# Six local attention and FFN layers on one core: other cyclic orders of the engines' work, scores in two parts, the result stored in three groups

## The chip, the cores and the metric

The kernel runs on one core of one Trainium2 chip. The metric is the time of one execution in microseconds (us) on the device. The kernel before took 2111.31 us, the median of 3 runs (2110.09 to 2112.6).

## The reference

The input x is 4 batches of 512 tokens of 128 values. Three short stages come first (cross attention, a ternary FFN and a second attention); the change leaves them alone. Then six layers follow, each a local attention and an FFN with residual sums. Cut to what matters:

```python
for i in range(6):                                   # x: 4 x 512 x 128
    x = attn_layer(shift_tokens(x), ...) + x         # 16 heads of 64, windows of 32 tokens
    x = ffn_layer(shift_tokens(x), ...) + x          # layer norm, 128 -> 341 gated, gelu, -> 128

def attn_layer(x, Wqkv, qs, ksc, Wo):
    q, k, v = split(x @ Wqkv)                        # 128 -> 3 x 1024
    q, k = l2norm(q) * qs, l2norm(k) * ksc
    q, k = rotary(q) , rotary(k)                     # two products and a sum of swapped halves
    return local_attention(q, k, v) @ Wo             # own window and the one before it, masked softmax
```

## The kernel before, in words

**Halves.** `local_layers` cuts the work of the six layers into 48 halves: layer l, batch b, u = 0 or 1 for the first or second 256 tokens (`half`, L1053). xT holds x with the 128 values on the partitions. A half has two tiles t of 128 tokens. Its jobs on TensorE (PE), in the order of the data: `project(t, j)` (L1619), 12 of them, j < 4 for queries and keys and j = 4, 5 for values; `turn_qk(t, g)` (L1627), 8 groups of transposes of rotated queries and keys; `score(g2)` (L1630 to L1654), 2; `turn_p(s)` (L1663), 4; `weigh(s)` (L1685), 4, probabilities times values; `turn_o(s)` (L1700), 4; `project_out` (L1710); `turn_mid` (L1719); `turn_xn` (L1727); three products of the first FFN layer (L1733); `second_layer` (L1760).

**The other engines.** ScalarE (ACT) squares each projection (L1462), copies it out of PSUM (`take_raw`, L1468), works out the inverse roots (`norm_roots`, L1484 to L1488), copies the transposes (L1502, L1513, L1520), makes the exponentials (`exps`, L1507), the root of the variance (`variance_root`, L1526), the normalised input (`take_normalised`, L1537) and the gates (L1548). `use_gelu` (L1541) and `use_exp` (L1552) load function tables ahead of their use. VectorE (DVE) sums the squares (`norms`, L1272), scales q and k (`scale`, L1301), takes half of the values (`take_v`, L1311), subtracts the maxima of the scores (`shift`, L1318 and L1321), divides (`take_o`, L1329 and L1332), adds the residual (`add_attention`, L1348), makes `statistics` (L1355) and `normalise` (L1372 to L1379), `hidden` (L1392) and `add_ffn` (L1405), which ends the half. GpSimd (POOL) rotates one tile after the other in six instructions (`rotate`, L1220 to L1228); once in a layer it makes tables (L1208). SyncE (SP) loads weights and moves values into shifted places (L1161).

**The order.** Each engine runs one written list, `work`, over and over. `run(k, job)` in step s does the job for half s - k, so several halves are under way at once. `all_halves` (L1106) unrolls the first 8 steps, loops five times over 8 steps, and then runs the steps past the last half, in which jobs whose half doesn't exist are left out. An engine never passes an instruction that waits. PE's products go through three PSUM banks in turn (`RING`, L971); before it writes one, PE waits until the product that last had the bank is taken out (`ring_free`, L1092). ACT's list counts its steps one behind PE's.

**The end.** When the last xT is written (L1405), PE transposes it back in 16 tiles (L1815, L1816), DVE adds each tile to x_sb (L1450), four tiles of PSUM being in use, and then `store` (L1819) sends all of x_sb to memory with one DMA (L1824) in a block of its own.

## Time and profile before

| what | before |
|---|---|
| median of 3 runs | 2111.31 us |
| profiled execution, its own time | 2111.59 us |
| its span, first to last instruction | 2109.4 us |
| mean granted TensorE clock | 0.962 |
| PE busy | 1891.3 us (90%) |
| PE weight loads | 1281.3 us (61%) |
| POOL busy | 1525.3 us (72%) |
| ACT busy | 1472.5 us (70%) |
| DVE busy | 1395.7 us (66%) |
| first projection of the local layers | 260.6 us |
| last `add_ffn` ends | 2099.85 us |

The first 260 us belong to the stages that the change leaves alone. The span is 2.2 us shorter than the profiled execution's own time; what lies around it is taken as fixed.

### The profile page before, as it was taken

The page shows a single profiled execution, that of the slowest core. Times are in us where ns is not written, and L with a number is a line of the kernel's source. Part 1 is how long each engine was busy: PE and PEld are TensorE (multiplying, and loading weights), DVE is VectorE, ACT ScalarE, POOL GpSimd, SP SyncE. Part 2 cuts the span into 40 slices and gives each one's busy share as a digit, 9 for nine tenths or more (in the row PEclk, how much of TensorE's full clock was granted, in tenths as well). Part 3 has the DMA queues.
Part 4 walks back from the last instruction along what each step waited for, and adds up shares of the span by engine and source line. Part 5 has one row for each costly group of instructions (what it writes and reads, how often), then busy time and mean ns, then how long its engine had stood idle before and what let it go on. Part 6 is the DMA issues. An engine that isn't in the chain of part 4 may idle for free. (4 is left out here: it accounts for less than half of the span.)

```text
span 2109.4 us, 81580 instructions
## 1 busy us (share of the span) xinstructions
PE 1891.3 (90%) x32022; PEld 1281.3 (61%) x32022; DVE 1395.7 (66%) x3031; ACT 1472.5 (70%) x2923; POOL 1525.3 (72%) x795
## 2 busy tenths in 40 slices
PE   7998547899999998999999999999999999999985
PEld 4666324566666665666666666666666656666663
DVE  3588535677767776766776677767677666677653
ACT  4567468777767776777777777767777767777742
POOL 1389658777877877877777778778777778777730
PEclk8899579999999999999999999999999999999997
DMA  3500001011112111021111121011211101111110
GB/s 93 163 1 1 4 27 30 20 33 31 33 28 83 31 33 29 23 73 38 33 31 34 28 82 31 22 32 31 68 43 33 31 21 33 50 33 28 33 31 21
DMA packets 50223, 80.36 MB, mean 38 GB/s; under 512 B 13179, under 2 KB 35501, under 8 KB 49069
## 3 DMA queue, kind: packets, MB, share of 16 engines
q1 hardware_dynamic: 49149, 73.94, 12.6%
q8 instruction: 269, 4.41, 0.9%
q10 hardware_dynamic: 528, 1.05, 0.2%
q14 instruction: 117, 0.96, 0.1%
q0 software_dynamic: 160, 0.00, 0.0%
HBM read 23.48 MB, written 3.57 MB: 13 GB/s over the span
## 5 line engine op out<-in xcount | busy, mean ns | idle before, releaser
L1220 POOL TENSOR_TENSOR rot<-raw,tab 128x1024 f32<-128x1024 f32 x192 | 452.9, 2359 | 373.2 <-DVE raw L1301 212.2
L1619 PE MATMUL ps_l<-wqkv,xT 128*128 (+1 forms) x1152 | 596.9, 622 | 47.3 <-ACT raw L1468 12.7
L1222 POOL TENSOR_TENSOR raw<-raw,tab 128x1024 f32<-128x1024 f32 x192 | 452.5, 2357 | 15.1
L1272 DVE TENSOR_REDUCE ps_l<-sq 128x8 f32<-128x512 f32 x384 | 260.2, 688 | 96.7 <-ACT sq L1462 96.7
L1462 ACT ACTIVATE sq<-ps_l 128x512 f32<-128x512 f32 x384 | 230.1, 599 | 130.5 <-PE ps_l L1619 128.9
L1619 PEld LDWEIGHTS ps_l<-wqkv,xT 128*128 128x128 f32 x1152 | 191.0, 192 | 186.9 <-issue 106.8
L1627 PE MATMUL ps_l<-ident,rot 128*128 128x128 f32 x1536 | 229.1, 277 | 19.0 <-POOL rot L1228 9.0
L1513 ACT ACTIVATE prT_l<-ps_l 128x512 f32<-128x512 f32 x192 | 114.8, 598 | 181.1 <-PE ps_l L1663 181.1
L1301 DVE TENSOR_TENSOR raw<-raw,ps_l 128x1024 f32<-128x1024 f32 x192 | 232.3, 1210 | 0.3
L1227 POOL TENSOR_TENSOR rot<-rot,raw 128x1024 f32<-128x1024 f32 x96 | 226.0, 2354 | 7.5
L1468 ACT ACTIVATE raw<-ps_l 128x512 f32<-128x512 f32 x384 | 225.9, 603 | 7.7 <-POOL rot L1228 7.7
L1627 PEld LDWEIGHTS ps_l<-ident,rot 128*128 128x128 f32 x1536 | 178.3, 143 | 79.4 <-issue 44.3
L1228 POOL TENSOR_TENSOR rot<-rot,raw 128x1024 f32<-128x1024 f32 x96 | 226.0, 2354 | 0.0
L1685 PE MATMUL ps_l<-v_l,prT_l 64*32 64x65 f32 x6144 | 173.6, 226 | 13.5 <-issue 11.3
L1685 PE MATMUL ps_l<-vs,prT_l 64*32 64x65 f32 x6144 | 168.7, 226 | 12.8 <-issue 12.8
L1710 PE MATMUL ps_l<-oT,lwo 128*128 128x256 f32 x768 | 175.5, 382 | 2.3 <-ACT oT L1520 2.3
L1710 PEld LDWEIGHTS ps_l<-oT,lwo 128*128 128x128 f32 x768 | 146.8, 191 | 42.4 <-issue 21.5
L1318 DVE TENSOR_REDUCE mx_l<-ps_l 128x8 f32<-128x512 f32 x192 | 131.0, 682 | 62.6 <-PE ps_l L1650 62.5
L1685 PEld LDWEIGHTS ps_l<-v_l,prT_l 64*32 64x32 f32 x6144 | 136.3, 106 | 51.3 <-issue 50.6
L1650 PEld LDWEIGHTS ps_l<-kT_l,qT 64*32 64x32 f32 x12288 | 128.2, 105 | 60.6 <-issue 60.2
L1520 ACT ACTIVATE oT<-ps_l 128x512 f32<-128x512 f32 x192 | 114.6, 597 | 71.4 <-PE ps_l L1701 68.1
L1332 DVE TENSOR_TENSOR o_l<-ps_l,den_l 128x512 f32<-128x512 f32 x192 | 132.8, 691 | 45.0 <-PE ps_l L1701 41.3
(227 smaller groups left out, 3525.1 us busy)
## 6 DMA issues: line engine op xcount, KB each, us to landing
vs<-v_l SPq DMA_DIRECT2D x48, 390.0 KB, 3.8
vs<-v_l SPq DMA_DIRECT2D x120, 130.0 KB, 3.4
vs<-v_l SPq DMA_DIRECT2D x48, 260.0 KB, 3.2
wqkv<-in_wqkv SPq DMA_DIRECT2D x6, 1536.0 KB, 8.3
lwo<-in_lwo SPq DMA_DIRECT2D x48, 64.0 KB
vw_flat<-vw_rows SPq DMA_DIRECT2D x4, 616.0 KB
vw<-vw_flat SPq DMA_DIRECT2D x4, 576.0 KB, 4.2
lw<-in_w SPq DMA_DIRECT2D x6, 341.0 KB
```

Of the source, the lines that this page charges most:

```text
L1220: pool.tensor_tensor(w, r, tab[:, u, 2 * k, t:t + 1, :].broadcast_to([P, HEADS, DH]), ALU.mult).then_inc(rot_step, 1)
L1222: pool.tensor_tensor(r, r, tab[:, u, 2 * k + 1, t:t + 1, :].broadcast_to([P, HEADS, DH]), ALU.mult).then_inc(rot_step, 1)
L1227: pool.tensor_tensor(w[:, :, 0, :], w[:, :, 0, :], r[:, :, 1, :], ALU.add)
L1228: pool.tensor_tensor(w[:, :, 1, :], w[:, :, 1, :], r[:, :, 0, :], ALU.add).then_inc(rotated, 1)
L1272: dve.tensor_reduce(n2[:, t, 8 * j:8 * j + 8], sq[:, i % NSQ, :].rearrange("p (h d) -> p h d", d=DH), X_AXIS, ALU.add).then_inc(n2_done, 1)
L1301: dve.tensor_tensor(r, r, inverse, ALU.mult).then_inc(scaled, 1)
L1462: act.activation(sq[:, i % NSQ, :], ring("project", t, j), ACT.Square).then_inc(sq_ready, 1)
L1468: act.activation(raw[:, t, j * BANK:(j + 1) * BANK], ring("project", t, j), ACT.Copy).then_inc(raw_out, 1)
L1619: pe.matmul(ring("project", t, j), xT[:, b, c0:c0 + P], w, start=True, stop=True).then_inc(proj_made if j < 4 else values_projected[t], 1)
L1627: last = pe.transpose(ring("qk", t, g)[:, c * P:(c + 1) * P], rot[:, t, (4 * g + c) * P:(4 * g + c + 1) * P], ident[:, :])
L1685: last = pe.matmul(ps[WIN * g:WIN * g + WIN, PB_O + xy, j * DV:(j + 1) * DV], prT[rows, s % 2, j, WIN * g:WIN * g + WIN], places[xy][g][ro ...
L1710: last = pe.matmul(ring("project_out")[:, 0:HALF], wo[:, c, :], oT[:, c, :], start=(c == 0), stop=(c == PAIRS - 1))
```

## The change

`score` is cut into two parts of four heads each: part 0 waits, writes the mask into both banks and does half of the products, part 1 does the other half and signals. The waits are the same. The result goes out in three groups: tiles 0 to 7, 8 to 13, and 14 to 15. The first two are transposed by PE inside `turn_xn` of the last half, into the banks of the scores and of the attention's output, and added by DVE behind `normalise` of the last half; only the last group comes after the last `add_ffn`. SP sends each group with a DMA of its own, and `store` is gone. The cyclic orders of PE, DVE and ACT, and with them the ring, are other ones; DVE's list now reaches over 5 halves instead of 4. POOL's and SP's loops stay.

```diff
-def local_layers(nc, x_sb, ident, shared, a):
+def local_layers(nc, x_sb, ident, shared, a, out):
...
+        RING = [("project", 1, 2), ("xn",), ("project", 1, 3), ("p", 3), ("o", 2), ("gates_0_1",),
+                ("gate_2_value_0",), ("project", 0, 0), ("values_1_2",), ("project", 0, 1), ("o", 3),
+                ("project", 0, 2), ("qk", 0, 0), ("project_out",), ("p", 0), ("project", 0, 3), ("project", 1, 4),
+                ("project", 0, 4), ("project", 1, 5), ("p", 1), ("qk", 0, 1), ("second_layer",), ("o", 0),
+                ("qk", 0, 2), ("qk", 0, 3), ("p", 2), ("project", 0, 5), ("qk", 1, 0), ("qk", 1, 1), ("qk", 1, 2),
+                ("project", 1, 0), ("qk", 1, 3), ("mid",), ("o", 1), ("project", 1, 1)]
...
+        OUT = ((0, 8, 0), (8, 6, 2), (14, 2, 0))
...
+            for g, (n0, k, _) in enumerate(OUT):
+                sp.wait_ge(f_done, g + 1)
+                sp.dma_start(out.rearrange("b (i p) d -> p (b i) d", p=P)[:, n0:n0 + k, :], x_sb[:, n0:n0 + k, :]).then_inc(stored, 16)
+            sp.wait_ge(stored, 16 * len(OUT))
...
+            def add_layers(g):
+                n0, k, bank = OUT[g]
+                dve.wait_ge(f_turned, g + 1)
+                x = x_sb[:, n0:n0 + k, :].rearrange("p n (w d) -> p n w d", w=2)
+                y = ps[:, bank:bank + 2, 0:k * DH].rearrange("p w (n d) -> p n w d", n=k)
+                dve.tensor_tensor(x, x, y, ALU.add).then_inc(f_done, 1)
...
                 last.then_inc(xn_ready, 1)
+                if isinstance(h, int) and h == HALVES - 1:
+                    add_layers(0)
+                    add_layers(1)
...
-            def score(l, b, u, g2):
+            def score(l, b, u, g2, part):
...
-                for j in range(QUAD):
+                for j in range(2 * part, 2 * part + 2):
...
-                last.then_inc(scores, 2)
+                if part == 1:
+                    last.then_inc(scores, 2)
...
+            def turn_result(g):
+                n0, k, bank = OUT[g]
+                pe.wait_ge(x_new, 4 * B + 2 * (HALVES - 2 * B) + n0 + k)
+                if g == 0:
+                    pe.wait_ge(shifted, STEPS * HALVES)
+                elif g == 1:
+                    pe.wait_ge(o_out, STEPS * HALVES)
+                else:
+                    pe.wait_ge(f_done, 1)
+                for i in range(k):
+                    b, t = divmod(n0 + i, NT)
+                    pe.transpose(ps[:, bank, i * DH:(i + 1) * DH], xT[0:DH, b, t * P:(t + 1) * P], ident[0:DH, 0:DH])
+                    last = pe.transpose(ps[:, bank + 1, i * DH:(i + 1) * DH], xT[DH:P, b, t * P + 1:(t + 1) * P + 1], ident[DH:P, DH:P])
+                last.then_inc(f_turned, 1)
...
             def turn_xn(l, b, u):
                 h = half(l, b, u)
+                if isinstance(h, int) and h == HALVES - 1:
+                    turn_result(0)
+                    turn_result(1)
...
-            all_halves(dve, 4, work)
+            all_halves(dve, 5, work)
...
+            turn_result(2)
```

The new order of PE, whole:

```python
run(1, project, 1, 2); run(2, score, 0, 0); run(4, turn_xn); run(1, project, 1, 3); run(2, score, 0, 1);
run(3, turn_p, 3); run(3, turn_o, 2); run(4, gates_0_1); run(3, weigh, 3); run(4, gate_2_value_0);
run(0, project, 0, 0); run(2, score, 1, 0); run(4, values_1_2); run(0, project, 0, 1); run(3, turn_o, 3);
run(2, score, 1, 1); run(0, project, 0, 2); run(1, turn_qk, 0, 0); run(3, project_out); run(2, turn_p, 0);
run(0, project, 0, 3); run(1, project, 1, 4); run(2, weigh, 0); run(1, project, 0, 4); run(1, project, 1, 5);
run(2, turn_p, 1); run(1, turn_qk, 0, 1); run(4, second_layer); run(2, turn_o, 0); run(1, turn_qk, 0, 2);
run(2, weigh, 1); run(1, turn_qk, 0, 3); run(2, turn_p, 2); run(1, project, 0, 5); run(1, turn_qk, 1, 0);
run(1, turn_qk, 1, 1); run(1, turn_qk, 1, 2); run(0, project, 1, 0); run(1, turn_qk, 1, 3); run(3, turn_mid);
run(2, weigh, 2); run(2, turn_o, 1); run(0, project, 1, 1)
```

The new order of DVE:

```python
run(1, scale, 0, 0); run(1, scale, 0, 1); run(2, take_v, 0, 5); run(3, take_o, 1); run(4, statistics);
run(1, norms, 1, 0); run(3, take_o, 2); run(4, normalise); run(1, norms, 1, 1); run(1, norms, 1, 2);
run(1, norms, 1, 3); run(1, norms_ready, 1); run(2, shift, 0); run(2, shift, 1); run(1, inverse_norms, 1);
run(3, take_o, 3); run(4, hidden, 0); run(1, scale, 1, 0); run(4, hidden, 1); run(4, hidden, 2);
run(0, norms, 0, 0); run(0, norms, 0, 1); run(1, scale, 1, 1); run(0, norms, 0, 2); run(3, add_attention);
run(2, shift, 2); run(0, norms, 0, 3); run(0, norms_ready, 0); run(2, take_o, 0); run(1, take_v, 0, 4);
run(0, inverse_norms, 0); run(2, shift, 3); run(4, add_ffn)
```

The new order of ACT:

```python
run(3, exps, 0); run(1, square, 0, 2); run(1, take_raw, 0, 2); run(2, take_qk, 0, 0); run(3, take_p, 0);
run(3, exps, 1); run(1, square, 0, 3); run(1, take_raw, 0, 3); run(2, take_v, 1, 4); run(1, norm_roots, 0);
run(2, take_v, 1, 5); run(3, take_p, 1); run(2, take_qk, 0, 1); run(3, exps, 2); run(3, take_oT, 0);
run(2, take_qk, 0, 2); run(2, take_qk, 0, 3); run(3, take_p, 2); run(3, exps, 3); run(2, take_qk, 1, 0);
run(2, take_qk, 1, 1); run(2, take_qk, 1, 2); run(1, square, 1, 0); run(1, take_raw, 1, 0);
run(2, take_qk, 1, 3); run(3, take_oT, 1); run(4, variance_root); run(1, square, 1, 1); run(1, take_raw, 1, 1);
run(1, square, 1, 2); run(1, take_raw, 1, 2); run(4, take_normalised); run(1, square, 1, 3);
run(1, take_raw, 1, 3); run(3, take_p, 3); run(3, take_oT, 2); run(1, norm_roots, 1); run(1, use_gelu);
run(4, gates, 0); run(4, gates, 1); run(4, gates, 2); run(0, square, 0, 0); run(0, take_raw, 0, 0);
run(0, square, 0, 1); run(0, take_raw, 0, 1); run(3, take_oT, 3); run(4, use_exp)
```

## Rows read from the trace of the kernel before

**Rows 1.** The page: busy time by engine; instruction packets, MB, share.

```profile
PE 1891.3 (90%) x32022; PEld 1281.3 (61%) x32022; DVE 1395.7 (66%) x3031; ACT 1472.5 (70%) x2923; POOL 1525.3 (72%) x795
...
q8 instruction: 269, 4.41, 0.9%
```

**Rows 2.** Stretches: us; busy PE, PEld, DVE, ACT, POOL; clock; DMA.

```profile
873.70:1166.40 292.70, 275.13 (x5138) 186.91 (x5136) 204.26 (x417) 214.43 (x430) 228.56 (x105) 1.00 0.14 39
...
1161.75:1175.80 14.05, 12.97 (x423) 9.08 (x423) 9.21 (x18) 9.68 (x20) 13.10 (x6) 1.00 0.13 32
...
425.80:1994.40 1568.60, 1482.82 (x27608) 1006.74 (x27607) 1097.67 (x2237) 1151.77 (x2301) 1227.59 (x557) 1.00 0.14 38
```

**Rows 3.** Who PE waited for in that layer: us in total, times, longest.

```profile
PE ps_l L1685 <- issue: 4.1, 4, 1.1
PE ps_l L1619 <- issue: 2.8, 1, 2.8
PE ps_l L1650 <- issue: 2.5, 2, 1.9
PE ps_l L1719 <- DVE xmid L1348: 2.4, 8, 0.3
PE ps_l L1663 <- issue: 1.5, 1, 1.5
```

**Rows 4.** Timeline of PE in one step: start, us, operation, [idle before].

```profile
1951.32 0.41 PE L1719 MATMUL ps_l<-ident,xmid 128*128 128x128 f32 x2 [0.29 <-DVE xmid L1348]
1951.57 4.00 PE L1619 MATMUL ps_l<-wqkv,xT 128*128 x8
1955.40 0.38 PE L1727 MATMUL ps_l<-ident,xn_l 128*128 128x128 f32 x2
```

**Rows 5.** Timeline: a transpose on PE, PE's next work, ACT's copy of it.

```profile
1137.00 0.66 PE L1663 MATMUL ps_l<-ident,pr_l 128*128 128x128 f32 x4
...
1137.49 0.60 PE L1627 MATMUL ps_l<-ident,rot 128*128 128x128 f32 x4
...
1137.77 0.60 ACT L1513 ACTIVATE prT_l<-ps_l 128x512 f32<-128x512 f32 x1 [1.21 <-PE ps_l L1663]
```

**Rows 6.** Timeline of POOL: first rotation of halves 0, 4, 47, and the last.

```profile
280.81 2.35 POOL L1220 TENSOR_TENSOR rot<-raw,tab 128x1024 f32<-128x1024 f32 x1 [16.97 <-DVE raw L1301]
...
425.77 2.37 POOL L1220 TENSOR_TENSOR rot<-raw,tab 128x1024 f32<-128x1024 f32 x1 [2.94 <-PE ps_l L1627]
...
1994.37 2.36 POOL L1220 TENSOR_TENSOR rot<-raw,tab 128x1024 f32<-128x1024 f32 x1 [3.87 <-PE ps_l L1627]
...
2026.13 2.36 POOL L1228 TENSOR_TENSOR rot<-rot,raw 128x1024 f32<-128x1024 f32 x1
```

**Rows 7.** Timeline of ACT at the start of the local layers.

```profile
266.63 1.28 ACT L1541 ACT_TABLE_LOAD   x1
...
275.45 1.28 ACT L1484 ACT_TABLE_LOAD   x1
```

**Rows 8.** Timeline of PE in the last 30 us.

```profile
2079.59 5.38 PE L1710 MATMUL ps_l<-oT,lwo 128*128 128x256 f32 x16 [0.78 <-ACT oT L1520]
...
2089.50 0.41 PE L1727 MATMUL ps_l<-ident,xn_l 128*128 128x128 f32 x2 [3.06 <-DVE xn_l L1379]
2090.67 5.49 PE L1733 MATMUL ps_l<-xc,lw 128*128 128x256 f32 x12 [0.76 <-ACT xc L1537]
```

**Rows 9.** Timeline of DVE and SP at the end.

```profile
2098.85 1.00 DVE L1405 SCALAR_TENSOR_TENSOR xT<-ps_l,lb,xmid 64x256 f32<-64x256 f32 x2 [1.72 <-PE ps_l L1760]
...
2100.22 3.25 DVE L1450 TENSOR_TENSOR x_sb<-x_sb,ps_l 128x128 f32<-128x128 f32 x16 [0.37 <-PE ps_l L1816]
...
2103.96 0.40 SPq L1824 DMA_DIRECT2D out<-x_sb  x1
```

**Rows 10.** DMA issues: KB, us to landing: the result, and a small load.

```profile
out<-x_sb SPq DMA_DIRECT2D x1, 1024.0 KB, 5.1
...
ident<-in_ident SPq DMA_DIRECT2D x1, 64.0 KB, 1.8
```

More of the change, by code:

```diff
@@ L1409, in work @@
                 run = at_half(halves)
+                run(1, scale, 0, 0)
+                run(1, scale, 0, 1)
+                run(2, take_v, 0, 5)
+                run(3, take_o, 1)
+                run(4, statistics)
+                run(1, norms, 1, 0)
+                run(3, take_o, 2)
+                run(4, normalise)
+                run(1, norms, 1, 1)
+                run(1, norms, 1, 2)
+                run(1, norms, 1, 3)
                 run(1, norms_ready, 1)
+                run(2, shift, 0)
@@ L1764, in work @@
                 run = at_half(halves)
-                run(2, project, 0, 5)
-                run(1, project, 1, 0)
+                run(1, project, 1, 2)
+                run(2, score, 0, 0)
                 run(4, turn_xn)
-                run(3, weigh, 1)
-                run(3, turn_o, 0)
-                run(2, turn_qk, 0, 2)
-                run(2, turn_qk, 0, 3)
+                run(1, project, 1, 3)
+                run(2, score, 0, 1)
+                run(3, turn_p, 3)
+                run(3, turn_o, 2)
@@ L1797, in work @@
-                run(3, turn_o, 3)
-                run(0, project, 0, 2)
-                run(0, project, 0, 3)
-                run(3, project_out)
-                run(2, turn_p, 2)
-                run(1, turn_qk, 0, 1)
+                run(0, project, 0, 1)
+                run(3, turn_o, 3)
+                run(2, score, 1, 1)
+                run(0, project, 0, 2)
+                run(1, turn_qk, 0, 0)
+                run(3, project_out)
+                run(2, turn_p, 0)
+                run(0, project, 0, 3)
@@ new lines, in work @@
+                run(1, project, 1, 4)
+                run(2, weigh, 0)
+                run(1, project, 0, 4)
+                run(1, project, 1, 5)
+                run(2, turn_p, 1)
+                run(1, turn_qk, 0, 1)
+                run(4, second_layer)
+                run(2, turn_o, 0)
+                run(1, turn_qk, 0, 2)
+                run(2, weigh, 1)
+                run(1, turn_qk, 0, 3)
+                run(2, turn_p, 2)
+                run(1, project, 0, 5)
+                run(1, turn_qk, 1, 0)
```

193 lines of the change are left out of this document (72 added, 121 removed).

## The prediction

> **What bounds the kernel now.** I read the page first. PE is busy for 1891 us of the span, POOL for 1525, DVE and ACT for less [rows 1]. Next, the stretches. From POOL's first rotation of half 4 at 425.8 us to that of half 47 at 1994.4 us [rows 6] the pipeline is full: 43 halves in 1568.6 us, a **pitch** of 36.48 us, of which PE is busy for 1482.8 / 43 = 34.5 us and idle for 2.0 [rows 2]. POOL is busy for 28.5 us a half, ACT for 26.8, DVE for 25.5, so PE sets the pitch, and only its idle 2.0 us can go. Then the waits of PE in one layer: 17.6 us idle in 8 halves, and 10.9 us of it stand in four rows as "issue", where PE waited for nothing that the profile shows; the data wait that comes back in every half is 0.3 us for xmid [rows 3]. So about 1.4 us a half is issue and 0.7 us is data.
>
> The span splits at POOL's rotations: **start** to 425.8; **43 pitches**, 1568.6; half 47's rotation, 1994.4 to 2028.5, 34.1; from there to the end of the last `add_ffn` at 2099.85, the **drain**, 71.4; and the **result**, 9.5. Together 2109.4. The profiled execution took 2.2 us more, and the median is 0.3 us under that.
>
> **The issue idle.** PE's queue of instructions has 269 packets for 2 x 32022 records of products and weight loads [rows 1], 238 records each. On average PE gets through (5138 + 5136) / 292.7 = 35 records a us; in the dense stretch, two scores and three `weigh`, it gets through (423 + 423) / 14.05 = 60 [rows 2]. The idle stands before L1685 and L1650, the products with the most instructions per us (4.1 and 2.5 us of the 10.9), up to 1.9 us at once [rows 3]. I read it as PE running ahead of its instructions. The old list has a score (130 products in the records), `weigh`, a score, `weigh`, `weigh` within 14 us. The new list cuts the scores into four pieces with other work between; counting its jobs, the densest 14 us hold some 365 products, 730 records, 52 a us. I take half of the issue idle as gone: **-0.7** us a half. The ends are 0 and -1.1, since the idle of 2.8 us once in a layer before L1619 [rows 3], at the loop's turn, stays in any case.
>
> The Trainium skill (Runtime: NRT & Kernel Launch, Instruction fetch mechanics) says that blocks of 256 instructions are fetched while the current one runs, and that the pace of issue hides this. By that rule the term is 0; it is a rival below. The packet size agrees with it (238 records each).
>
> **The split itself.** No instruction is added but the second part's set-up; two more changes of operands a score. Bounds 0 and +0.3 us a half; I take **+0.1**.
>
> **Data waits in the new orders.** PE's work a half is the same, so I went along the new list and looked at each product that waits for its bank or its data. A copy by ACT costs 0.28 us from PE's next start to ACT's, and 0.60 us [rows 5]; the whole way, transposes, ACT's copy, next product, took 1.17 us in the tail [rows 8]. Most places have 1.3 us of PE work or more for it. Tight are: `project(1, 2)` behind `turn_o(1)` with one projection of 0.96 us [rows 4] between them, about 0.1 short; `turn_qk(1, 2)` behind DVE's `take_v(0, 5)`, 0.1 short; `second_layer` behind `take_v(1, 5)`, 0 to 0.3; `project(1, 4)` behind `add_attention`, like the 0.29 us of before [rows 4]. The norm is the longest: before, `turn_xn` comes 4.1 us after `turn_mid`, with four projections between and no idle [rows 4]. In the new list `weigh(2)`, `turn_o(1)`, two projections and a part of a score lie between, 4.7 us by my count, but ACT's `variance_root` now stands behind the copy of `turn_o(1)`, and DVE's `normalise` behind `take_o(2)`, both of which wait for that same `turn_o(1)`. The chain then takes 4.2 to 5 us. All together 0.6 to 1.4 us against 0.7 now; I take 0.9, **+0.2**. POOL has 34 - 28.5 us to spare: its tile 0 starts after `scale(0, 0)`, its tile 1 after `scale(1, 0)`, half a step apart. SP's moves of values have over half a step before `weigh(0)`. DVE over 5 halves costs nothing by itself.
>
> The new pitch is 36.48 - 0.7 + 0.1 + 0.2 = 36.1 (36.08). 43 of them make **1552**, 16 less.
>
> **The start.** Before the first rotation at 280.8 ACT loads the gelu table (1.28 us) and so has to load two more, one at L1484 and one like it at L1486 [rows 7]. In the new list `use_gelu` stands for half s - 1, behind the first roots: 3 x 1.28 = 3.8 us go. The third projection no longer waits for a bank, about 2 us. So the first rotation is at 275. From there to half 4's, before took 145 us; POOL alone needs 4 x 28.5 = 114. The reloads come back in steps 2 to 4, but rotations stand closer in the new list. I take 135, so half 4's first rotation is at **410**, 16 earlier; ends 390 and 420.
>
> **The drain.** Half 47 no longer has `weigh` for steps 1 to 3 behind the norm and the FFN of half 46: `project_out` now comes before `second_layer` of the half ahead, and only `turn_p(3)`, `turn_o(2)`, `weigh(3)` stay behind its `turn_xn`. From the end of the last rotation: 5.2 us to the end of step 48 (four `turn_qk`, `turn_mid`, `weigh`, `turn_o`); step 49 has 19.3 us of PE work and 3.7 of waits, half for the norm; step 50 has 10.5 of work and 8.5 of waits (two norms at about 3 us each, as the 3.06 [rows 8], the rest gates and copies); from the last `turn_xn` to the end of `add_ffn` 2099.85 - 2089.50 = 10.4, as before [rows 8, 9]. Sum 57.6. `project_out` took 5.38 us there [rows 8], about 1.9 more than I put, and I add 1.5 for issue: **61**, 10.4 less. Ends 57 and 69.
>
> **The result.** 9.5 us before: 16 tiles, 3.25 us of DVE, then 5.1 us of landing [rows 9, 10]. Now two tiles are left: 0.4 for transposes, 0.4 for the sum, 0.5 to the DMA's issue, a landing between 1.8 and 5.1 us (64 KB and 1024 KB [rows 10]; it has 128 KB), I take 2.6, and 0.3 of end: **4.2**, 5.3 less. The other 14 tiles: PE's 28 transposes stand ahead of the last `turn_xn`, in its wait of 3.06; DVE's two sums, at most 14 x 0.2 = 2.8 us, stand behind `normalise`, beside 5.49 us of products [rows 8]. Without that cover they would cost up to 3 us each. Two more DMAs are under way meanwhile, and nothing queues behind them on SP.
>
> **Sum.** 410 + 1552 + 34.1 + 61 + 4.2 = 2061.3 in the span; with 2.2 - 0.3 around it **2063 us**, against 2111.3.
>
> **The rivals.**
> - Issue idle stays (27%). For it: the skill's rule, and PE still has the same number of instructions. Against: where it stands [rows 3]. Pitch 36.8, 43 x 0.7 = 30 more: 2093.
> - The ends give little (15%). The change is said to lay a half over fewer steps, yet `project(0, 0)` to `second_layer` is 4.5 steps of the new list and was 3.9: in the steady part a half takes longer. If the drain follows that and the start stays at 36 us a half, both lose about 10: 2084.
> - Slower (10%). The norm's chain, `turn_mid`, DVE, ACT behind the copy of `turn_o(1)`, `normalise`, `turn_xn`, sets the pitch: each late `turn_xn` also holds the score's second part. It decides from a pitch of 36.1 + 48 / 43 = 37.2. At 6 us for the chain against 4.7 and issue unchanged the pitch is about 37.6: 2063 + 43 x 1.5 = 2128. Against it: 4.1 us sufficed before with no idle [rows 4].
> - A balance of longer pitch and shorter ends, within 0.2%: 3%.
>
> **The numbers.** My forecast has 45%. A measurement of this kernel can tell about 0.2%, 4 us, from no change. Faster: 45 + 27 + 15 = 87%; same 3%; slower 10%. The range runs from 2038 (all issue idle that can go, start at 390, drain 57) to 2100 (issue stays and the data waits are at their upper end); the slower case is left out.
>
> **What would show it.** Right: pitch between rotations of halves 4 and 47 near 36.1, PE's issue rows in a layer halved, first rotation near 275, last `add_ffn` some 61 us after the last rotation, one DMA of 128 KB at the end. Wrong: issue rows as before; a new row of `turn_xn` waiting for xn by over 0.5 us in each half; or a drain of 70 us.

## The result and the profile after

The changed kernel takes **2014.34 us** (median of 4 runs, 2007.62 to 2015.41) against 2111.53 of the kernel before on the same chip: ratio 0.9533, 95% interval 0.9511 to 0.9555, or 97 us less. The prediction had 2063 with a range of 2038 to 2100. The sign was right; the size was half of what came, and the time lies below the range.

The profiled execution took 2015.22 us, with a span of 2013.4. The page after: busy time by engine (share of the span, count), and PE's instruction packets (count, MB, share).

```profile
PE 1873.9 (93%) x31919; PEld 1279.2 (64%) x32022; DVE 1400.1 (70%) x3018; ACT 1456.3 (72%) x2920; POOL 1525.5 (76%) x795
...
q8 instruction: 269, 4.41, 1.0%
```

The work is that of [rows 1], and the number of packets too. Stretches of the kernel after: us; busy PE, PEld, DVE, ACT, POOL; granted clock; DMA share; GB/s. The first is the full pipeline (POOL's first rotation of half 4 to that of half 47), the second one turn of the layer loop, the third five steady steps inside it.

```profile
410.59:1915.71 1505.12, 1472.01 (x27523) 1005.99 (x27608) 1101.96 (x2237) 1141.93 (x2301) 1227.53 (x556) 0.99 0.14 39
830.40:1111.60 281.20, 274.11 (x5122) 187.33 (x5136) 205.01 (x416) 212.59 (x428) 228.63 (x105) 0.99 0.15 41
898.00:1068.00 170.00, 169.45 (x3200) 116.02 (x3208) 127.92 (x260) 132.04 (x268) 140.31 (x61) 1.00 0.16 46
```

The 43 pitches take 1505.1 us, 35.00 each, against 1568.6 and 36.48 [rows 2]. In the steady steps PE is busy for 169.45 of 170 us, 34.0 us a half: there PE is the bound, and almost no idle is left to take away. What lies between 34.0 and 35.0 is nearly all at the loop's turn, the branch back to the start of its body, which is taken four times (the body runs five times). PE's waits in that turn of the loop (us in total, times, longest), all of them:

```profile
PE ps_l L1631 <- issue: 2.6, 1, 2.6
PE ps_l L1639 <- DVE v_l L1316: 2.2, 1, 2.2
PE ps_l L1663 <- issue: 0.8, 1, 0.8
PE ps_l L1714 <- issue: 0.6, 1, 0.6
```

In [rows 3] the like list began with 4.1 and 2.5 us of issue in front of `weigh` and of a score, and had xmid eight times. All that is gone, and every line here stands once in eight halves.

The other marks. POOL's timeline after, with the first rotations of halves 0, 4 and 47 and the last one, as [rows 6]:

```profile
277.43 2.35 POOL L1225 TENSOR_TENSOR rot<-raw,tab 128x1024 f32<-128x1024 f32 x1 [11.19 <-DVE raw L1306]
...
410.59 2.37 POOL L1225 TENSOR_TENSOR rot<-raw,tab 128x1024 f32<-128x1024 f32 x1 [1.49 <-DVE raw L1306]
...
1915.71 2.37 POOL L1225 TENSOR_TENSOR rot<-raw,tab 128x1024 f32<-128x1024 f32 x1 [2.50 <-DVE raw L1306]
...
1944.89 2.38 POOL L1233 TENSOR_TENSOR rot<-rot,raw 128x1024 f32<-128x1024 f32 x1
```

DVE's timeline at the end, as [rows 9]:

```profile
1997.06 2.08 DVE L1377 TENSOR_TENSOR x_sb<-x_sb,ps_l 128x1024 f32<-128x1024 f32 x2
...
2009.17 1.00 DVE L1421 SCALAR_TENSOR_TENSOR xT<-ps_l,lb,xmid 64x256 f32<-64x256 f32 x2 [3.02 <-PE ps_l L1793]
2010.74 0.42 DVE L1377 TENSOR_TENSOR x_sb<-x_sb,ps_l 128x256 f32<-128x256 f32 x1 [0.57 <-PE ps_l L1749]
```

PE's timeline there, as [rows 8]:

```profile
1997.20 0.69 PE L1760 MATMUL ps_l<-ident,xn_l 128*128 128x128 f32 x2 [2.32 <-DVE xn_l L1392]
1998.65 3.78 PE L1766 MATMUL ps_l<-xc,lw 128*128 128x256 f32 x8 [0.76 <-ACT xc L1549]
```

The DMA issues of the result (KB, us to landing), as [rows 10]:

```profile
out<-x_sb SPq DMA_DIRECT2D x1, 512.0 KB, 3.3
out<-x_sb SPq DMA_DIRECT2D x1, 384.0 KB, 3.7
out<-x_sb SPq DMA_DIRECT2D x1, 128.0 KB, 1.8
```

Read as the prediction cut the span: half 4's first rotation at 410.6 (425.8 before); 43 pitches 1505.1 (1568.6); half 47's rotation 31.6 (34.1); from there to the end of the last `add_ffn` at 2010.17, the drain, 62.9 (71.4); the result 3.2 (9.6). The differences are 15.2, 63.5, 2.5, 8.5 and 6.4, together 96. The two early sums of DVE, 2.08 us, and PE's 28 transposes stand inside waits, and the last DMA lands in 1.8 us.

### The profile page after: what moved, and what is told of

It is laid out like the page before. It is cut to its first block and busy times, and to the rows that moved or that the text cites. A ratio compares the mean times of both kernels' runs of the same rounds, so it can differ in the third digit from the quotient of the medians.

```text
span 2013.4 us, 81419 instructions
## 1 busy us (share of the span) xinstructions
PE 1873.9 (93%) x31919; PEld 1279.2 (64%) x32022; DVE 1400.1 (70%) x3018; ACT 1456.3 (72%) x2920; POOL 1525.5 (76%) x795
## 3 DMA queue, kind: packets, MB, share of 16 engines
q1 hardware_dynamic: 49181, 73.95, 13.2%
## 5 line engine op out<-in xcount | busy, mean ns | idle before, releaser
L1663 PEld LDWEIGHTS ps_l<-kT_l,qT 64*32 64x32 f32 x12288 | 135.6, 106 | 94.9 <-issue 94.9
L1699 PEld LDWEIGHTS ps_l<-v_l,prT_l 64*32 64x32 f32 x6144 | 134.5, 105 | 70.1 <-issue 70.1
L1663 PE MATMUL ps_l<-kT_l,qT 64*32 64x64 f32 x12288 | 168.6, 226 | 6.3 <-issue 6.3
L1699 PE MATMUL ps_l<-v_l,prT_l 64*32 64x65 f32 x6144 | 166.1, 225 | 2.0 <-ACT prT_l L1525 1.9
L1766 PE MATMUL ps_l<-xc,lw 128*128 128x256 f32 (+1 forms) x576 | 159.5, 401 | 3.7 <-ACT gate L1560 2.9
L1699 PE MATMUL ps_l<-vs,prT_l 64*32 64x65 f32 x6144 | 161.3, 225 | 0.2 <-issue 0.2
L1724 PEld LDWEIGHTS ps_l<-oT,lwo 128*128 128x128 f32 x768 | 142.2, 190 | 18.5 <-ACT oT L1532 1.0
```

The costliest lines, as they stand in the source:

```text
L1663: last = pe.matmul(ps[WIN * g:WIN * g + WIN, PB_S + par, c:c + 64], qT[rows, u, 4 * g2 + j, WIN * w:WIN * w + WIN], kT[rows, u, 4 * g2 + j ...
L1699: last = pe.matmul(ps[WIN * g:WIN * g + WIN, PB_O + xy, j * DV:(j + 1) * DV], prT[rows, s % 2, j, WIN * g:WIN * g + WIN], places[xy][g][ro ...
L1724: last = pe.matmul(ring("project_out")[:, 0:HALF], wo[:, c, :], oT[:, c, :], start=(c == 0), stop=(c == PAIRS - 1))
```

## The experiments

For each run the same stretch was added up from the trace: PE's idle between POOL's first rotations of halves 4 and 47, divided by 43 and sorted by what ended it. "Turn" is the part of the issue idle in pieces over 1.8 us, which stand at the loop's turn but for one of 1.87 us in each of two kernels in the old order (before, and before written out). Idle pieces too small for a releaser make up what is missing to the pitch (0.03 to 0.22 us). The traces of before and of the first place record two mask products more in each half (27607 products before, 27521 to 27523 in the pitches of the others of this table), though the kernels execute the same ones: that puts 0.14 us of before under PE busy which elsewhere is among the small pieces.

| kernel | median, us | ratio to before | pitch | PE busy | issue (of it turn) | data |
|---|---|---|---|---|---|---|
| before | 2111.5 | 1 | 36.48 | 34.48 | 1.36 (0.29) | 0.59 |
| after | 2014.3 | 0.9533 | 35.00 | 34.23 | 0.44 (0.28) | 0.21 |
| joined at the second place | 2059.4 | 0.9771 | 35.94 | 34.09 | 0.74 (0.31) | 0.94 |
| joined at the first place | 2040.2 | 0.9657 | 35.58 | 34.33 | 0.73 (0.31) | 0.49 |
| before, scores in two parts | 2120.3 | 1.0052 | 36.70 | 34.95 | 0.76 (0.25) | 0.77 |
| after, written out | 1981.4 | 0.9392 | 34.22 | 34.02 | 0.08 (0) | 0 |
| before, written out | 2087.1 | 0.9892 | 35.69 | 34.15 | 1.14 (0.04) | 0.20 |

**1. The split undone, in the new order.** Both parts of a score stand together where the second one was.

```diff
-run(2, score, 0, 0)
 run(4, turn_xn); run(1, project, 1, 3)
+run(2, score, 0, 0)
 run(2, score, 0, 1)
...
-run(2, score, 1, 0)
 run(4, values_1_2); run(0, project, 0, 1); run(3, turn_o, 3)
+run(2, score, 1, 0)
 run(2, score, 1, 1)
```

> The new kernel with both parts of each score side by side again, at the place of the second part; nothing else. Theory A (instructions run out over some 14 us: the stretch counts, not the single score): that stretch holds about as many products as before the edit, so 2012 to 2024 us and at most 0.3 us of issue idle a half. Theory B (a burst counts: 130 products of one score at once empty the supply): 0.7 to 1.1 us of issue idle a half come back, 2044 to 2062 us. Theory C (the idle went because the new order leaves every copy its time, and the split has nothing to do with it): 2010 to 2018 us, and no issue idle.

2059.41 us, ratio 0.9771 (0.9740 to 0.9803). PE's waits in 700 to 1000 us:

```profile
PE ps_l L1760 <- DVE xn_l L1392: 6.4, 8, 1.0
PE ps_l L1663 <- issue: 3.7, 4, 1.4
```

The time is in the range of theory B, but for another reason: of the two things that came back the larger is not issue idle. `turn_xn` waits 0.8 us in each half for the norm, since the score's first part had covered it. Against this place the split is worth 45 us, more than half of it as a cover. It has a price too: a whole score takes PE 1.41 us here from its first product to the next job, a part 0.79 after, so that two scores in four parts cost 0.3 us a half more.

**2. The other place.** Both parts where the first one was.

```diff
 run(2, score, 0, 0)
+run(2, score, 0, 1)
 run(4, turn_xn); run(1, project, 1, 3)
-run(2, score, 0, 1)
...
 run(2, score, 1, 0)
+run(2, score, 1, 1)
 run(4, values_1_2); run(0, project, 0, 1); run(3, turn_o, 3)
-run(2, score, 1, 1)
```

> The new kernel with both parts of each score side by side at the place of the first part. In the run with them at the second part's place the pitch was 35.94 against 35.00, of which 0.73 us were a data wait (turn_xn for xn, 0.77 to 1.0 us a half) and 0.30 issue. Theory A (the first part of a score is the work that covers the norm's chain ahead of turn_xn; a whole score there covers it as well): the wait of turn_xn is gone, the pitch is 35.2 to 35.5, the time 2020 to 2035 us. Theory B (a whole score at once is bad wherever it stands, since it empties PE's supply of instructions): issue idle as in that run or more, 2045 to 2065 us.

2040.15 us, ratio 0.9657 (0.9624 to 0.9690). PE's waits in 700 to 1000 us:

```profile
PE ps_l L1663 <- issue: 4.1, 7, 1.0
...
PE ps_l L1766 <- ACT raw L1480: 2.4, 8, 0.3
```

The wait for the norm is gone and another one, of 0.3 us a half in front of the gates, has come: with the second part no longer ahead of the gates, they are early. Theory A had the wait right and theory B the issue idle, 0.73 us a half; the time lies between their two ranges. Neither of the two places tried for a joined score is without a wait; its two parts cover two waits. Against the better place the split is worth 26 us.

**3. The split alone, in the old order,** with one short job between the parts.

```diff
-run(2, score, 0); run(1, project, 1, 3)
+run(2, score, 0, 0); run(1, project, 1, 3); run(2, score, 0, 1)
...
-run(2, score, 1); run(2, turn_p, 0)
+run(2, score, 1, 0); run(2, turn_p, 0); run(2, score, 1, 1)
```

> The kernel before, with its old orders, and each score in two parts with one short job between them (a projection, a transpose of probabilities). Theory A: the 14 us stretch is as dense as it was, so the issue idle of 1.4 us a half stays and the time is 2105 to 2118 us. Theory B: no more bursts of a whole score, the issue idle goes, 2050 to 2080 us. Theory C: the orders are the old ones, 2105 to 2118 us.

2120.3 us, ratio 1.0052 (1.0034 to 1.0069): 0.5% slower. No theory had this: the issue idle is not the 1.4 us of theory A, and the time is not that of theory B. Issue idle fell by 0.6 us a half, near the 0.7 of the prediction, but the time did not follow: data waits rose by 0.18, small pieces by 0.17, and the busy time by 0.47, of which 0.31 are the products of the scores (3.23 us a half for 2.92), as in 1. One data wait in front of a score's mask, in one layer:

```profile
PE ps_l L1643 <- DVE pr_l L1321: 2.7, 7, 1.1
```

**4. The three groups alone, in the old order** (`add_layers`, `turn_result` and the three DMAs as in the change, in the places where half 47 has `normalise` and `turn_xn`).

> The kernel before with the result in three groups alone, old orders, scores whole. My sum gave 5.3 us for this part: the tail after the last add_ffn falls from 9.5 to 3.2 us as in the new kernel, 2104 to 2107 us. Rival: the earlier transposes and sums delay the last norm or the gates, the gain is under 2 us, 2109 to 2112 us.

2100.67 us, ratio 0.9956 (0.9941 to 0.9970), 9.7 us less than before in the same batch (2110.32). From the end of the last `add_ffn` to the end it takes 3.1 us, against 9.6: 6.5 us of the 9.7 are the result's own, near what was expected of it; the other 3 us, by which the time lies below the expected range, are within the spread of the runs.

**5. use_gelu in its old place.**

```diff
-run(1, use_gelu)
+run(0, use_gelu)
```

> The new kernel with use_gelu run for the current half, as the kernel before does, so that the gelu table is loaded in step 0 ahead of the first inverse roots. I put 3 x 1.28 = 3.8 us of the start down to that. Theory: the first rotation 3 to 4 us later and the time 2016 to 2019 us. Rival: POOL's next rotations hide it, first rotation later but the one of half 4 where it was, 2012 to 2016 us.

2019.98 us, ratio 0.9557 (0.9525 to 0.9590), 5.6 us over the changed kernel. From the first local projection to the first rotation it takes 17.9 us, against 14.4 after and 20.2 before: 3.5 us more, near the 3.8 of three table loads of 1.28 us [rows 7]. It is not hidden: half 4's first rotation comes at 419.2 us for 410.6.

**6. The loop over the layers written out,** for PE, DVE and ACT.

```diff
-with eng.Fori(1, L) as l:
-    for p in range(2 * B):
-        work([(l + s // (2 * B), s // 2 % B, s % 2) for s in range(p, p - deep, -1)])
-for s in range(HALVES, HALVES + deep - 1):
+for s in range(2 * B, HALVES + deep - 1):
     work(known(s))
```

> The new kernel with the loop over layers 1 to 5 of PE, DVE and ACT written out, so that they never branch back. In the new kernel a step takes 34.03 us, but the one at the loop's turn about 42.6, four to five times. Theory (the turn itself costs it: the engines wait for their first instructions behind a branch): each turn falls to about 34 us, 5 x 8.6 = 43 us less, 1968 to 1980 us. Rival (the layer's change costs it: tables of POOL, loads of weights): nothing goes, 2008 to 2018 us.

1981.44 us, ratio 0.9392 (0.9369 to 0.9414), faster than both kernels. All that is left in 830 to 1112 us:

```profile
PE ps_l L1660 <- issue: 0.6, 2, 0.3
```

The branches back cost the changed kernel 33 us. The trace of after has four that are taken, at 796.7, 1080.0, 1360.1 and 1642.2 us, and a fifth at 1921.0, behind which the loop is left. So a turn costs 8.2 us. The expectation had 8.6 a turn, near that, but five turns, and so 43 us. In the pitches, 15 of the 33 us are issue idle, 9 are waits for data, and 9 are PE's own products, which took longer. The granted clock accounts for these. In the kernel after it stood at 0.50, the lower of its two levels (1.2 GHz), in five stretches, 20.4 us in all, and fell each time during an idle of PE of 2.0 us or more or within 1.4 us behind one; in the written-out kernel it stayed at 1.00 (2.4 GHz) from the first to the last pitch. One such stretch after, and the whole pipeline of the written-out kernel, in the columns of [rows 2]:

```profile
802.30:809.10 6.80, 5.67 (x136) 3.42 (x136) 1.54 (x4) 2.53 (x5) 1.94 (x1) 0.50 0.01 2
411.27:1882.77 1471.50, 1462.98 (x27523) 1002.25 (x27608) 1100.62 (x2237) 1137.64 (x2301) 1227.25 (x556) 1.00 0.15 40
```

The same edit on PE alone, and on DVE alone:

> The changed kernel, with the loop over the layers written out on PE alone; DVE and ACT still turn theirs 5 times. All three written out gave 1981 us, 33 less than the changed kernel. Theory A (the turn costs PE's own idle, 2.6 + 0.8 + 0.6 us in front of a projection, a score and turn_o): that part goes, DVE's wait of 2.2 us for v_l stays, so 5 x 4 to 6 = 20 to 30 us of the 33 go and the time is 1989 (1983 to 1995). Theory B (DVE's turn sets the pace, and PE's idle behind it is covered once DVE is late): the time falls by under 12 us, 2002 to 2014.

> The changed kernel, with the loop over the layers written out on DVE alone; PE and ACT still turn theirs 5 times. Theory A (PE's own turn costs most): only DVE's wait of 2.2 us a turn goes, 5 x 2.2 = 11 us, so 2003 (2000 to 2007), and PE's issue idle of 2.6 us in front of a projection stays. Theory B (DVE's turn is the one that sets the pace): 20 us or more go, 1981 to 1994.

PE alone gives 1994.82 us (0.9465, 0.9424 to 0.9507), DVE alone 2000.22 (0.9472, 0.9434 to 0.9510). The first takes 20 us away and leaves PE's wait of 2.3 us a turn for DVE's v_l; the second takes 14 away and leaves 3.6 us of PE's issue idle. Theory A has both times. 20 and 14 make the 33, so neither engine's turn hides behind the other.

**7. The old order written out.**

> The kernel before, with the loop over the layers written out on PE, DVE and ACT, as in the run with the changed kernel written out. The loop is turned 5 times in 43 halves; in the changed kernel its turns cost 8.6 us each, and writing it out took 33 us away and left 0.08 us of issue idle a half. Theory A (most of PE's issue idle of before is made by dense stretches of the list, and only 0.29 us a half of it by the turn): the pitch falls from 36.48 to 35.6 to 35.9 us, PE keeps 0.9 to 1.1 us of issue idle a half in front of the scores, and the time is 2111 - 30 = 2081 (2070 to 2090). Theory B (the turn makes PE run short of instructions for a long while behind it, so all issue idle hangs on the loop): issue idle falls to 0.1 a half, the pitch to 35.0, and the time to 2111 - 65 = 2046 (2035 to 2060).

2087.05 us, ratio 0.9892 (0.9854 to 0.9930). Theory A holds: 1.14 us of issue idle a half stay without any turn. PE's waits in 873.7 to 1166.4 us, the stretch of [rows 3]:

```profile
PE ps_l L1682 <- issue: 4.7, 4, 1.4
PE ps_l L1647 <- issue: 3.8, 3, 1.3
PE ps_l L1716 <- DVE xmid L1345: 1.5, 8, 0.2
PE ps_l L1624 <- issue: 1.4, 2, 0.7
```

So both orders have a turn, and most of what tells them apart is the issue idle, the larger part of it in front of `weigh` and of the scores: 1.14 us a half against 0.08, of 1.47 between the two written-out pitches.

**8. More instructions, in a dense or a sparse place.** Four jobs a half of 40 waits each on a semaphore that has long been reached: behind each part of a score, or all behind `project_out`.

```diff
+def idle_waits(l, b, u):
+    for _ in range(40):
+        pe.wait_ge(set_done, SET)
```

> The new kernel with 40 extra waits on a semaphore that has long been reached behind each of the four score parts: 160 instructions a half more in PE's queue, no work for the array, in the dense stretch. Theory A (issue idle is a supply of instructions that runs out in the dense stretch; 730 records in 14 us become 890): 0.7 to 1.5 us of issue idle a half, 2045 to 2085 us. Rival (issue idle has nothing to do with the number of instructions): under 0.3 us a half, 2010 to 2028 us.

> The control of the run before: the same 160 waits a half behind project_out, where PE has 16 long products in 3.5 us. If the density of the stretch counts, most of it is hidden: 2012 to 2030 us. If each extra instruction costs its time wherever it stands, the same time as with the waits in the dense stretch, within 8 us.

2626.66 us (1.242) and 2351.07 (1.1133). The waits cost time of their own wherever they stand, 13.2 and 7.0 us a half for 160 of them, so the pair does not isolate how PE is fed, and no theory of either run had its time. The page counts 85362 instructions in either against 81419: 3943 more, about half of the 160 x 48 = 7680 waits, so two waits share an instruction. That is 80 instructions for 7.0 us, 0.09 us each, in the better case.

**9. Density put back, without the turn.** First two parts of scores went next to `weigh(3)` in the written-out changed kernel:

```diff
-run(2, score, 0, 1)
 run(3, turn_p, 3); run(3, turn_o, 2); run(4, gates_0_1)
+run(2, score, 0, 1)
 run(3, weigh, 3)
+run(2, score, 1, 0)
 run(4, gate_2_value_0); run(0, project, 0, 0)
-run(2, score, 1, 0)
```

> The changed kernel with the loop written out on all three engines (1981 us, pitch 34.22, issue idle 0.08 us a half, none for data), and in PE's list two parts of scores moved next to weigh(3), one right ahead of it and one right behind: 192 small products in about 3 us. The same jobs, products and waits as there, so only the density differs, and no turn of the loop. Theory A (PE's idle called issue comes from dense stretches of small products, when a stretch of 10 us holds more than about 57 records a us): issue idle comes back, 0.3 to 0.6 us a half in front of a score or weigh, pitch 34.5 to 34.9, time 1981 + 43 x 0.3 to 0.6 = 1994 to 2007. Theory B (it comes from the loop and from scores placed behind late data, density has no part in it): issue idle stays under 0.15 a half and the time within 1977 to 1990, unless a wait for data comes up that the trace names (a score's bank, or exps of the step ahead).

2136.06 us (1.015, 1.0125 to 1.0175). Issue idle did come back, 0.50 us a half, but the trace names a bank's wait that costs four times as much: 2 us in each half in front of the mask of `score(1, 0)`.

```profile
PE ps_l L1652 <- DVE pr_l L1323: 15.6, 8, 2.6
PE ps_l L1696 <- issue: 3.4, 3, 1.3
```

So each move was made by itself: `score(0, 1)` alone next to `weigh(3)`, and `weigh(3)` alone next to `score(1, 0)`.

> The changed kernel written out (1981 us, pitch 34.22, issue idle 0.08 a half), with one part of a score, score(0, 1), moved three places down to right ahead of weigh(3); score(1, 0) stays in its place, so that its bank is free as before (that bank's wait of 2 us a half spoiled the run before). Theory A (dense stretches make the issue idle): 0.1 to 0.4 us a half of it come back, time 1985 to 1999. Theory B (density has no part; the idle comes where PE has been held up for data shortly before): with no wait for data the issue idle stays under 0.15 and the time is 1977 to 1986.

> The changed kernel written out, with weigh(3) moved two places down to right ahead of score(1, 0). Theory A (dense stretches make the issue idle): 0.1 to 0.4 us a half of it come back. Theory B: it stays under 0.15 us. DVE's take_o(3) stands behind weigh(3) and ahead of turn_o(3), which is now 3.1 us of products away; a wait for data there, 0 to 0.5 us a half, would show as a row of turn_o waiting for DVE's o_l or of a bank. Time by theory A 1985 to 2010, by theory B 1977 to 1990 (with that wait up to 2003).

The first took 2029.16 us (0.9612, 0.9582 to 0.9641), above both expected ranges, with 0.50 us of issue idle a half and 0.59 for data; the second 1978.12 (0.9366, 0.9329 to 0.9403), with 0.11 and none. Its interval overlaps that of 6, so it is no better. PE's waits of the first in 420 to 1900 us:

```profile
PE ps_l L1763 <- ACT raw L1477: 16.1, 41, 0.4
PE ps_l L1696 <- issue: 15.7, 13, 1.5
PE ps_l L1652 <- DVE pr_l L1323: 8.4, 29, 0.3
PE ps_l L1660 <- issue: 4.2, 7, 1.1
```

Either kernel is as dense as the other, and as the changed kernel: at most 57 to 58 records a us over 10 us in each. Theory A of both runs, that density as such makes the idle, falls. Then the same two jobs as in the first, with the gates' products between them:

```diff
-run(4, gates_0_1); run(2, score, 0, 1); run(3, weigh, 3)
+run(2, score, 0, 1); run(4, gates_0_1); run(3, weigh, 3)
```

> The changed kernel written out, with score(0, 1) two places lower than there, ahead of gates_0_1; so against the run with score(0, 1) right ahead of weigh(3) (2029 us, issue idle 0.50 a half) only these two jobs, score(0, 1) and gates_0_1, change places, and the gates' long products, 1.0 us, stand between the two dense jobs. Theory A (PE runs short where one packet of instructions, some 240 records, is gone through in under about 2 us): issue idle falls back to under 0.2 us a half. As the score also gives the gates more cover, the wait for raw of 0.39 us goes too; that for DVE's pr of 0.2 stays or goes; time 1978 to 1992. Theory B (the idle comes from moving that score down at all, by what it makes late, or from the density over 10 us and more, which is the same here): 0.3 to 0.5 us of issue idle a half stay, with a time of 1995 to 2015.

1993.85 us (0.9442, 0.9402 to 0.9481). Over the same stretch:

```profile
PE ps_l L1696 <- issue: 6.4, 14, 0.6
PE ps_l L1660 <- issue: 4.3, 7, 1.1
```

The idle in front of `weigh` comes as often as before (14 times for 13) and lasts 0.46 us for 1.21. It is shorter by 0.75 us, and 1.0 us of gates' products have come between the two dense jobs; with `turn_p` and `turn_o` there as well (6) it is gone. The places hardly move, only the length does. Neither theory had this time, nor did theory B of the first run fit, by which the idle comes where PE was held up for data shortly before: here PE waits for no data at all.

**10. Where the places are.** PE's timeline of the kernel before at the idles of two turns of the loop. The count behind x is what remains of the job behind the idle: 5 products of a score.

```profile
909.20 0.31 PE L1650 MATMUL ps_l<-kT_l,qT 64*32 64x64 f32 x5 [1.87 <-issue]
...
1201.37 0.31 PE L1650 MATMUL ps_l<-kT_l,qT 64*32 64x64 f32 x5 [1.60 <-issue]
```

It is the same product in each turn. In the written-out changed kernel the count grows by one each time, every 3839 products, which is six halves:

```profile
864.62 0.33 PE L1660 MATMUL ps_l<-kT_l,qT 64*32 64x64 f32 x10 [0.31 <-issue]
1069.63 0.33 PE L1660 MATMUL ps_l<-kT_l,qT 64*32 64x64 f32 x11 [0.33 <-issue]
1275.58 0.33 PE L1660 MATMUL ps_l<-kT_l,qT 64*32 64x64 f32 x12 [0.82 <-issue]
```

And where two idles follow each other closely outside of the loop's turn, they are mostly 123 to 126 products apart: some 250 records and their waits, near the 238 records to a packet of [rows 1]. A wait for data or a bank does not keep such a count; a border between packets of instructions does. To test it, PE got 64 waits on a reached semaphore once, ahead of its first local job, in three kernels.

```diff
+for _ in range(64):
+    pe.wait_ge(set_done, SET)
 all_halves(pe, 5, work)
```

> The run with score(0, 1) right ahead of weigh(3) (2029 us; issue idle 0.50 a half, in front of the 53rd to 60th and the 31st to 38th product of weigh and the 50th to 57th of a score), with 64 waits on a reached semaphore once on PE ahead of its first local job. Theory A (borders between packets of instructions, at a fixed count): each place moves up by 64 instructions or 32 products, so the score's to about its 20th product, where longer products are closer ahead of the border (idle there 0 to 0.2 us), and weigh's to the 21st to 28th (idle as now) and to the end of the score ahead (as now or more). Time within 15 us of 2029. Theory B (jobs, data or banks): the same places and lengths.

> The kernel before, with 64 waits on a reached semaphore once on PE ahead of its first local job. Theory A (borders): every place of issue idle in a layer moves up by 32 products or goes; as a dense job of 65 or 130 products fills 10 of some 47 us... of a step, other borders come into dense jobs, so that the sum stays between 0.7 and 1.5 us a half: time 2085 to 2125. Theory B: same places, 2109 to 2115.

> The changed kernel, with the same 64 waits. Theory A: its short idles (0.16 us a half outside of the loop's turn) move to other places, and as no dense job of the new list is over 66 products, they stay under 0.3 us a half; the turn's 8.6 us a layer may move by some us as the loop's first packet is cut elsewhere. Time 2005 to 2025, so the gain of the change is no luck with the borders. Theory B: same places, 2012 to 2017. If the gain were luck, the time would come out over 2030.

2031.50 us (0.9642, 0.9622 to 0.9661), 2123.39 (1.0064, 1.0044 to 1.0085) and 2036.39 (0.9656, 0.9638 to 0.9674). The kernel before, shifted, in two turns of the loop:

```profile
916.34 0.42 PE L1650 MATMUL ps_l<-kT_l,qT 64*32 64x64 f32 x21 [1.48 <-issue]
...
1209.88 0.42 PE L1650 MATMUL ps_l<-kT_l,qT 64*32 64x64 f32 x21 [1.48 <-issue]
```

21 products remain in place of 5: the idle moved up by **16 products**, and so did those in `weigh`, from the 52nd, 22nd, 59th and 30th product to the 36th, 6th, 43rd and 14th. Theory A said 32, as it took one instruction for a wait; with two waits to an instruction (8), 64 waits are 32 instructions or 16 products. Theory B, the same places, is out. The jobs, the data and the banks were untouched, so **the borders between packets set the places**. In the first of the three kernels, that with `score(0, 1)` ahead of `weigh(3)`, the idle at `weigh`'s 58th product moved to the 42nd, again by 16, and 0.43 us of issue idle a half stayed of 0.50.

The traces also show the packets themselves, 16 KB each, one after another on the DMA queue of [rows 1]. The queue is PE's: with PE's loop alone written out it has 258 packets, with DVE's alone the same 269. In the kernel before all 57 issue idles of the pitches, and in the kernel of 9 with `score(0, 1)` alone next to `weigh(3)` all 21, end when a packet has just come: PE's next product starts 1.2 to 2.0 us after the packet's landing and 2.2 to 3.2 us after its start, about 2.5 in the middle. Of all products in the pitches of the kernel before, 18% stand that far behind a packet's start. The idle of 1.87 us at 909.20 ends 2.83 us after the start of a packet and 1.46 after its landing. So **an issue idle is PE waiting for its next packet of instructions**, and its length is what the work of PE behind the packet's start leaves of some 2.5 us. The last comparison of 9 shows it in front of `weigh`: on average of 14 idles each, 1.29 us of work and 1.22 of idle in the one kernel, 2.09 and 0.46 in the other.

The two shifted kernels also price the luck with the borders. The shifted kernel before came out in its expected range of 2085 to 2125, 12 us over the kernel before (14 against the 2109.23 of it in the same batch). The shifted kernel after missed its own, 2005 to 2025, by 11 us, and lies above the 2030 that was named as the sign of luck; so part of the gain is just that. Its 22 us go like this: half 4's first rotation comes 6.6 us later (417.2), since the added waits hold up the first local projection (270.6 us for 263.0; in the kernel before 271.7 for 260.7); 12.8 us more of issue idle stand at the loop's turn; 3 us are data waits. PE's waits in one of its layers, 840 to 1121 us:

```profile
PE ps_l L1631 <- issue: 6.2, 1, 6.2
PE ps_l L1639 <- DVE v_l L1316: 2.4, 1, 2.4
PE ps_l L1760 <- ACT raw L1480: 1.2, 1, 1.2
PE ps_l L1663 <- issue: 0.5, 1, 0.5
```

Two packets, one behind the other, fall into the 6.2 us: they start 5.96 and 2.53 us ahead of the product that waits. In the kernel after one packet, 2.99 us ahead of it, ended the idle. Outside of the turn the issue idle stays at 0.13 us a half, against 0.16. So at the one other alignment tried, what the new order does to the scores and `weigh` is no luck; what the turn costs is. Shifted against shifted the two kernels are 87.0 us apart, a ratio of 0.959, where they were 97 apart.

## Why the prediction was wrong

The ends were right and the pitch was not: 46.9 of the 49 us missed stand in the 43 pitches, 1552 us forecast and 1505.1 measured.

- **Start:** 410 forecast, 410.6 measured; first rotation 275 and 277.4, since the first local projection, behind stages that the change leaves alone, came 2.3 us later (263.0 for 260.7). The gelu table was put at 3.8 us and measured 3.5 in 5.
- **Issue idle, -0.7 us a half:** the direction was right and so was the place [rows 3]; measured -0.92, from 1.36 to 0.44. It lies inside of the ends 0 and -1.1, and the loop's turn stays (0.28), as said. The reason was too coarse. The prediction counted records in the densest 14 us, 60 a us before and 52 after, and took half of the idle. The count of the new list was right (52.1 at most after), that of the old one too low (70.1 at most), and 9 and 10 show that it is the work just ahead of a packet's border that counts. The old score has 128 products in one piece, more than the 125 of a packet, and PE is through with them in 1.4 us, less than the 2.5 from a packet's start to PE's next product; the new list has no dense piece over 64 products.
- **Data waits, +0.2 us a half. This is the step that failed most.** It put 0.6 to 1.4 us and took 0.9, 0.2 more than before. Measured, they fell from 0.59 to 0.21, all but 0.3 us of it at the loop's four turns and none in the steady steps: 0.58 us a half off, 25 us in all. Each tight place was worked out with its margin near zero, and then the shortfalls were added as if all came true, with the 0.29 for xmid kept. The norm's chain was put at 4.2 to 5 us against a cover of 4.7. The cover was right: `turn_mid` at 1006.76 and `turn_xn` at 1011.49 in the kernel after, 4.73 us apart. The chain is shorter: in 1, with less cover, `turn_xn` comes 4.34 us behind `turn_mid` (918.67 and 923.01) after a wait of 0.77, so it takes 4.3 us. PE's timeline of the kernel of 1:

```profile
918.67 0.38 PE L1733 MATMUL ps_l<-ident,xmid 128*128 128x128 f32 x2
...
923.01 0.43 PE L1760 MATMUL ps_l<-ident,xn_l 128*128 128x128 f32 x2 [0.77 <-DVE xn_l L1392]
```

- **The split, +0.1 us a half:** its own price was the upper bound, 0.3: the products of the scores took 3.22 us a half after, 2.93 joined (1) and 2.92 before, and 3.23 in 3. Still PE's busy time fell by 0.25, from 34.48 to 34.23. Of that, 0.14 are the mask products that only the trace of before records. The rest is what the forecast took as fixed, the other products: in the new order those of `turn_o` took 0.43 us a half less, the projections 0.20, `turn_mid` 0.19 and `weigh` 0.16, while `turn_qk`, `turn_xn` and the gates took 0.55 more. Why a job's products take longer beside one neighbour than beside another is open, but for the 20.4 us at the lower clock (6).
- **Half 47's rotation** 34.1 forecast, 31.6 measured; **drain** 61 and 62.9; **result** 4.2 and 3.2, with the landing in 1.8 us where 2.6 was taken. The drain's row of the last `turn_xn`, 2.32 us of wait for the 3.06 of [rows 8], has the 28 transposes in front of it as foreseen.

By parts, a half took 1.08 us less than forecast: 0.58 for data, 0.35 for busy time with the split in it (0.14 of that only a matter of what is recorded), 0.22 for issue, and small pieces gave back 0.07.

**The rivals.** Issue idle stays: out. The Trainium skill (Runtime: NRT & Kernel Launch, Instruction fetch mechanics) says that instructions come in blocks of 256, of which the next is fetched while one runs, so that a border is mostly hidden. The trace agrees with the 256 (125 products with their loads and waits between idles) and shows that in the kernel before it was not hidden: up to 1.9 us at a border, 1.07 us a half outside of the turns. The same section says that a taken branch to a place outside of the fetched window stalls; the traces agree, with 2.3 to 6.8 us of PE's idle behind a turn, none in 6. Ends give little: out, they gave 32.6 us. The norm's chain sets the pitch: its mechanism is real, since it waits as soon as the score's first part is taken from behind it (1), but it needs 4.3 us, not 6. (Its pitch of 37.6 does not come out of its terms either: 36.1 with 1.3 us more of chain is 37.4, and with 0.7 of issue 38.1.)

The range failed because its low end was made of the issue idle, the start and the drain, and the data waits were not in it. The 25 us that they were off reach from 2038 to 2013, which would have held the time.

**What stays open:** what sets the start of a packet's transfer. Between it and the product that waits lie 0 to 121 products in the kernel before and its shifted one, so it is no fixed count, and without that the idle of a new order can't be worked out from its list alone. `weigh(3)` right ahead of half a score left only 0.11 us of issue idle a half, though 130 products fall within 2 us there, as many as where it came back: whether a border falls behind such a piece is part of it.

## What to carry to other kernels

An idle that the profile calls issue has a place: look whether it stands in front of the same product in each turn of the loop, or a fixed count apart. Then it is the instructions that are late, and not data or another engine; the packets on the instruction queue can be laid beside it. In this kernel it helped to keep long products between dense pieces, and to write out the loop. When PE is the bound, a long dense job can be worth cutting in two even at a price of its own (0.3 us a half here), because each part can cover another chain; and when margins near zero are summed, the end where none of them is missed belongs in the range.

## What the runs showed of the hardware

- A taken branch back of the loop of eight steps costs 8.2 us when PE, DVE and ACT turn together (33 us for four), slower products at the lower clock included, and its price depends on where the packets are cut: PE's idle behind the turn was 2.6 us in the layer shown of after, and 6.2 us in that of its shifted kernel.
- After the start of a packet of instructions PE's waiting product came 2.2 to 3.2 us later, in all 78 issue idles of two kernels.
- Two waits of PE on reached semaphores share one instruction, and such an instruction took 0.09 us of the pitch when 80 stood together.
- The same 32 instructions once at the start made two kernels slower by 12 and 22 us, of which 5.9 and 6.6 had come by half 4's first rotation. A difference of about 1% between two orders of a kernel like this may be the place of the borders and such a delay alone.
- The last DMA of 128 KB landed in 1.8 us, as long as the 64 KB of [rows 10].
